# VectorE's products in an SBUF ring of two instead of PSUM, a third remainder buffer for GpSimd, half the descriptor scratch

**Profiler page.** The page is one execution under the profiler, slowest core; times in us unless marked ns, Lnnn a source line. Parts: engine busy times, 40 slices in busy tenths (PEclk is TensorE's granted clock), DMA queues, the critical chain, the costliest instruction groups (busy, mean ns, idle before and its releaser), DMA issues.

```text
span 2473.3 us, 32883 instructions
## 1 busy us (share of the span) xinstructions
PE 2387.6 (97%) x8972; PEld 1625.0 (66%) x8972; DVE 2266.7 (92%) x2004; ACT 1460.1 (59%) x1738; POOL 2138.0 (86%) x1379
## 2 busy tenths in 40 slices
PE   0899999999999999999999999999999999999999
PEld 0566666666666666666666666666666666666666
DVE  1799999999999989999998999999999999999996
ACT  1456565565656556565665656656565665656664
POOL 6789898889898888999888988898899889988864
PEclk9999999999999999999999999999999999999999
DMA  3856665675756756765665756756765666856751
GB/s 89 290 181 220 228 221 192 192 230 182 260 193 202 230 173 212 239 206 186 211 226 180 251 182 201 240 178 223 236 197 191 211 224 190 264 172 200 241 177 38
DMA packets 277470, 504.67 MB, mean 204 GB/s; under 512 B 24736, under 2 KB 35504, under 8 KB 277184
## 3 DMA queue, kind: packets, MB, share of 16 engines
q1 hardware_dynamic: 256960, 499.02, 61.5%
q0 software_dynamic: 20480, 5.28, 1.9%
HBM read 478.66 MB, written 25.57 MB: 204 GB/s over the span
## 4 chain that ended last, share of the span: by engine, by line
PE 89%; POOL 6%; issue 3%; DMA 1%; DVE 1%; ACT 0%; POOLq 0%; SPq 0%; ACTq 0%
PE acc L829 85%; POOL emb L466 3%; POOL loP L476 3%; PE misc L869 1%; PE misc L877 1%; PE misc L870 1%; PE misc L838 1%; PE misc L884 0%; DMA rot<-x_scratch 0%; DVE zP L744 0%; DMA x_scratch<-x0T 0%; ACT hiD L590 0%; DVE zD L748 0%; DVE loD L756 0%; DMA emb<-in_tbl,ids_sb 0%
## 5 line engine op out<-in xcount | busy, mean ns | idle before, releaser
L476 POOL TENSOR_TENSOR loP<-zP,hiP 128x1024 fp32r<-128x1024 f32 (+1 forms) x576 | 1375.5, 2399 | 132.6 <-PE acc L829 95.3
L829 PE MATMUL acc<-zF,wF 128*128 128x512 f32 (+2 forms) x1920 | 902.6, 595 | 0.0
L585 ACT ACTIVATE hiP<-zP 128x1024 fp32r<-128x1024 f32 (+1 forms) x576 | 609.5, 1058 | 347.7 <-DVE zP L744 236.0
L590 ACT ACTIVATE hiD<-zD 128x1024 fp32r<-128x1024 f32 x448 | 460.0, 1027 | 535.0 <-DVE zD L748 319.2
L466 POOL DMA_INDIRECT emb<-in_tbl,ids_sb x640 | 608.8, 951 | 177.5 <-issue 148.7
L756 DVE TENSOR_TENSOR loD<-zD,hiD 128x1024 fp32r<-128x1024 f32 x448 | 547.8, 1223 | 74.7 <-ACT hiD L590 68.9
L829 PEld LDWEIGHTS acc<-zF,wF 128*128 128x128 f32 (+2 forms) x1920 | 361.6, 190 | 285.3 <-issue 247.8
L829 PE MATMUL acc<-hiP,wL 128*128 128x512 f32 (+1 forms) x1152 | 529.7, 460 | 3.5 <-ACT hiP L585 3.5
L829 PE MATMUL acc<-hiP,wH 128*128 128x512 f32 (+1 forms) x1152 | 453.9, 394 | 0.0
L829 PE MATMUL acc<-loP,wH 128*128 128x512 f32 (+1 forms) x1152 | 407.3, 435 | 13.0 <-POOL loP L476 12.7
L829 PE MATMUL acc<-hiD,wL 128*128 128x512 f32 x896 | 405.0, 452 | 4.4 <-ACT hiD L590 4.4
(11 more groups left out here) (73 smaller groups left out, 2141.7 us busy)
## 6 DMA issues: line engine op xcount, KB each, us to landing
bcB<-x_scratch SPq DMA_DIRECT2D x192, 1024.0 KB, 5.4
bcA<-x_scratch SPq DMA_DIRECT2D x128, 1024.0 KB
rot<-x_scratch SPq DMA_DIRECT2D x64, 1792.0 KB
x_scratch<-x0T SPq DMA_DIRECT2D x64, 390.0 KB
rep<-x_scratch SPq DMA_DIRECT2D x192, 78.0 KB
emb<-in_tbl,ids_sb POOLq DMA_INDIRECT x640, 2.4
bcA<-in_w_rows SPq DMA_DIRECT2D x2, 1280.0 KB, 9.0
wt<-in_W_top SPq DMA_DIRECT2D x2, 512.0 KB, 11.1
```

The source lines that it names most:

```text
L476: nc.gpsimd.tensor_tensor(loP[:rows, n % RPL, :, :], zP[:rows, n % RPZ, :, :], hiP[:rows, n % RPH, :, :].bitcast(F32), ALU.subtract).then_ ...
L585: nc.scalar.activation(hiP[:rows, n % RPH, :, :], zP[:rows, n % RPZ, :, :], ACT.Copy).then_inc(s_hiP, 1)
L590: nc.scalar.activation(hiD[:rows, n % RDH, :, :], zD[:rows, :, :], ACT.Copy).then_inc(s_hiD, 1)
L829: mm = nc.tensor.matmul(acc[:, layer, :], w, x, start=begin and t == 0, stop=end and t == len(terms) - 1)
```

**Timings so far.**

| what | value |
| --- | --- |
| median of 3 runs | 2472.29 us (2472.19 to 2473.71) |
| profiled execution's own time | 2475.11 us |
| its span | 2473.3 us |
| mean granted TensorE clock | 0.996 of full speed |
| TensorE busy (matmuls) | 2387.6 us, 97% |
| VectorE busy | 2266.7 us, 92% |
| GpSimd busy | 2138.0 us, 86% |
| ScalarE busy | 1460.1 us, 59% |

**Reference program.**

```python
e = jnp.stack([tbl_0[ids[:, 0]], ..., tbl_38[ids[:, 38]]], axis=1)   # 2048 x 39 x 16
x0 = xk = e
for idx, (W, b) in enumerate([(w0, b0), (w1, b1), (w2, b2)]):
    z = relu(jnp.einsum('bhd,bkd,hks->bsd', x0, xk, W) + b[None, :, None])   # s = 128
    if idx != 2:
        xk = z[:, :64, :]
        direct.append(z[:, 64:, :])
    else:
        direct.append(z)
z = jnp.sum(jnp.concatenate(direct, axis=1), axis=-1)
h = jnp.concatenate([z, dense_ctx], axis=1)
h = jnp.maximum(h @ W_top1 + b_top1, 0.0)
h = jnp.maximum(h @ W_top2 + b_top2, 0.0)
y = h @ W_top3
```

**Patch.** zD becomes an SBUF tensor of two buffers, used in turn by product number. VectorE's multiplication into a buffer waits for the remainder of the product two before it instead of the one before it. The ring of GpSimd's remainders, loP, goes from two buffers to three. The scratch for the descriptors of the gathers is set to 8192 bytes. VECTOR, TENSOR and all other orders stay as they are.

```diff
-RF, RPZ, RPH, RPL, RDH, RDL = 2, 3, 3, 2, 2, 2
+RF, RPZ, RPH, RPL, RDZ, RDH, RDL = 2, 3, 3, 3, 2, 2, 2
...
+        zD = sb("zD", [P, RDZ, 2, CHUNK])
...
-        zD = ps("zD", [P, 2, CHUNK])
...
-                    nc.scalar.activation(hiD[:rows, n % RDH, :, :], zD[:rows, :, :], ACT.Copy).then_inc(s_hiD, 1)
+                    nc.scalar.activation(hiD[:rows, n % RDH, :, :], zD[:rows, n % RDZ, :, :], ACT.Copy).then_inc(s_hiD, 1)
...
-                    wait_count(dve, s_loD, st.count("D", n))
-                    nc.vector.tensor_tensor(zD[:rows, 0:tiles, :], x0, xk, ALU.mult).then_inc(s_mulD, 1)
+                    wait_count(dve, s_loD, st.count("D", n + 1 - RDZ))
+                    nc.vector.tensor_tensor(zD[:rows, n % RDZ, 0:tiles, :], x0, xk, ALU.mult).then_inc(s_mulD, 1)
...
-                nc.vector.tensor_tensor(loD[:rows, n % RDL, :, :], zD[:rows, :, :],
+                nc.vector.tensor_tensor(loD[:rows, n % RDL, :, :], zD[:rows, n % RDZ, :, :],
                                         hiD[:rows, n % RDH, :, :].bitcast(F32),
                                         ALU.subtract).then_inc(s_loD, 1)
...
-    nc = bacc.Bacc("TRN2", target_bir_lowering=False, num_devices=1)
+    nc = bacc.Bacc("TRN2", target_bir_lowering=False, num_devices=1, dynamic_dma_scratch_size=8192)
```

**Outcome.** Slower: a run takes 14.8% more time than it did.

The kernel after takes 2839.28 us (median of 6 runs, 2838.01 to 2843.94), beside 2472.95 us for the kernel before. The ratio is 1.148, with a 95% interval of 1.147 to 1.150.

A forecast was written before the change was run, and what follows sets the result against it. TensorE bounded the kernel before; VectorE was to take over with 2267 + 320 - 25 = 2560 us, plus some 60 us before its work starts and part of 68.9 us of waits for ScalarE: about 2650 us, range 2500 to 2790.

The forecast's parts named there:

- Which engine would take over: TensorE, 2387.6 us busy, sets the end before; VectorE, 2266.7 us busy, can lose about 120 us before it takes over.
- VectorE's idle time: On VectorE, some 60 us before its work starts and part of its 68.9 us of waits for ScalarE.
- The collision: VectorE's remainder subtraction, both inputs in SBUF, can't read beside GpSimd's arithmetic, about 0.6 of the span; no-collision alternative: about 2455 us.
- The size of one wait: A VectorE remainder subtraction arriving at random waits 0.6 x 1.2 us, half of GpSimd's 2399 ns; in all 320 us.
- What the change removes: VectorE saves at most 25 us; GpSimd's 95.3 us of waits for TensorE go, of which TensorE feels little.
- neighbouring instructions: VectorE's remainder and next product, adjacent three times in each of 64 steps: 192 x 0.13 = 25 us at most.
- The third remainder buffer: On GpSimd, it takes away 95.3 us of waits for TensorE, of which TensorE feels little.
- Half the scratch: On GpSimd, it might delay some of 640 gathers, but GpSimd has room; no size given.
- GpSimd's losses: GpSimd may fall behind as well and TensorE may idle longer; named for the range, no size given.

**Why the prediction was wrong in size, and right in kind.**

**The main cause.** Moving the product from PSUM to SBUF left VectorE's remainder subtraction with two SBUF inputs, and it can't read them while GpSimd runs arithmetic that reads SBUF. It waits inside the instruction, so its duration rose from 1223 to 2330 ns, 448 times, 496 us of VectorE time, and VectorE became the limit: the kernel took 2839.28 us where it had taken 2472.95. With the product back in PSUM and everything else of the change kept, the subtraction took 1223 ns and the kernel 2476.42 us. With the product in SBUF as the only edit the kernel took 2923.28 us. In the kernel after, the 86 subtractions that started while GpSimd was idle took 1.23 us. With GpSimd writing zeros to all but 8 columns of its remainders instead of reading and subtracting, the subtraction took 1319 ns though both inputs were in SBUF, and none of the 125 that started during such a write was delayed.

**Which engine would take over: right.** The prediction said that TensorE sets the end with VectorE about 120 us behind it, and that VectorE would become the limit. VectorE went from 92% to 96% busy and leads the chain with 39%. VectorE's idle time was put at some 90 us, 60 before its work starts and the rest waits for ScalarE's high parts. It was 99.9 us: 62 ahead of its first product, but only 2.3 in waits for those high parts, where 30 were implied, and the rest in waits that the forecast didn't name. That this total came near is in part luck.

**The collision: right in kind.** It was forecast that the two engines can't read together, 0.6 of the arrivals meeting GpSimd. 302 of 448 started during a GpSimd arithmetic instruction, 0.67; their mean was 2.85 us and that of the others 1.26 us. The Trainium skill ("SBUF — State Buffer", "Who interferes with whom") says that a VectorE instruction with two SBUF inputs contends with a GpSimd instruction that reads SBUF and not with one that only writes it. The traces agree with both halves: 2.85 us in the mean for the 302 that met GpSimd arithmetic against 1.22 us with the product in PSUM, and no delay beside 125 writes.

**The size of one wait: wrong, and this is the step that failed.** The prediction took a wait as the rest of the one GpSimd instruction in flight, 1.2 us on average, 320 us in all. The waits came to 496 us, 176 us more, of the 189 us by which 2839.28 us lies above the forecast of 2650. Up to the end of the instruction that each subtraction had met, the trace after adds up to about 310 us, which is what was forecast. But a subtraction that has to wait is often not let in when that instruction ends. There were 141 occasions on which one was waiting while GpSimd went from one arithmetic instruction to the next without a pause, and at 90 of them it was passed over. 68 of the 448 waited on in this way, and these further waits add up to about 180 us; the longest subtraction lasted 9.14 us. Two runs bear it out. With a pause between all of GpSimd's arithmetic instructions none was passed over between two of them and none lasted over 4.05 us; 27 had started during a gather and still waited for the GpSimd subtraction right behind it (the kernel took 2805.34 us, with GpSimd as the limit in VectorE's place). With each GpSimd subtraction cut into two unpaused halves of 1350 ns, the rest of one instruction would have been about half as long; the mean was 2501 ns all the same, 138 were passed over, and the kernel took 2924.58 us. The same page of the Trainium skill, "SBUF — State Buffer" ("SBUF: two separate sides"), says that whichever engine starts first has the ports for the whole instruction and the other blocks fully. The full block agrees with the traces; its length doesn't, as the one of 9.14 us waited through the rest of one GpSimd instruction and four whole ones behind it.

**What the change removes: a little, as forecast.** Up to 25 us of VectorE were expected from neighbouring instructions; all of VectorE's other work lost 23 us of busy time. The places meant gave about as much: at 193 of them the next product had started 0.03 us after the end of a remainder and now starts 0.08 us before it, 21 us in all. The third remainder buffer was said to be worth little to TensorE; with the product in PSUM it is worth nothing (ratio 1.0008), since 95.3 us of GpSimd's waits for TensorE became 91.8 us of waits for ScalarE. Half the scratch did not lengthen a gather: 951 ns in that run, as before.

**GpSimd's losses: named in the range, not in the sum.** Gathers beside a running VectorE subtraction took 1.57 us where others took 0.95, GpSimd subtractions that started during one took 2.75 us where others took 2.39, and GpSimd's busy time rose by 300 us. It is 86% busy as before and has 4% of the chain that ended last, so this did not set the end.

**What to carry to other kernels.**

Beside a GpSimd that computes from SBUF most of the time, keep one input of every VectorE two-input operation in PSUM, and look for this before depth of rings: here the placement cost 15%, and a third remainder buffer for GpSimd moved nothing as long as the placement was right. Where two SBUF inputs can't be avoided, price the wait by GpSimd's unpaused runs and not only by what is left of one instruction. Pauses on GpSimd end the longest waits, but here they made GpSimd the limit and gained 34 us of 366. Such a wait shows as a longer mean duration of the operation and in no row of waits, so compare means before looking at idle time.

**What the runs showed of the hardware that was not expected.**

- A VectorE subtraction that waits for GpSimd can be passed over. At joints where GpSimd's next arithmetic instruction started 31 to 77 ns before the one ahead ended, it was passed over 90 times and let in 51 times in the kernel after, 363 and 100 times with the halves. What decides between the two is open: in the kernel after all 53 that had waited over 1.6 us by then were passed over, but so were 37 of the 88 that had waited less. At joints between arithmetic instructions with a pause of 78 ns or more (a wait of GpSimd for its own result) none was passed over, in any of the five runs with the product in SBUF and GpSimd's subtractions whole or in halves.
- Gathers issued by GpSimd are held up by a VectorE subtraction with two SBUF inputs: 1.57 us for 356 of them beside such a subtraction, 0.95 us for the other 284. With the product in PSUM they took 0.95 us on either side (299 beside, 341 not). Which of them is first matters: 296 gathers that started during the subtraction took 1.69 us, 60 that had started before it 0.96 us.
- A VectorE subtraction that starts during a gather can still wait for the GpSimd subtraction right behind the gather (10 to 22 ns later), though it started before that one. In those five runs the 46 that started at most 0.28 us after the gather did were not delayed, and the 40 that started 0.35 us or more after it all were. Of all that started during a gather this was one of 60 in the kernel after, and 27 of 41 with pauses between GpSimd's arithmetic. With GpSimd's subtraction cut to 8 columns none of 45 was late. Why is open.
- The mean granted TensorE clock was lower in the slower kernels, in which TensorE waits more: 0.996 before, with 86 us of the span in which TensorE is idle, 0.984 after with 328 us, and 0.974 with the product in SBUF as the only edit and 399 us. Idle time alone doesn't order them, as the run with pauses between GpSimd's subtractions had 0.967 with 360 us. What lowers the clock was not tried.
